# ScalarE evicts terms, transposed probabilities and the first gate ahead of the result

## The chip, the cores and the metric

The kernel runs on one core of one Trainium2 chip. The metric is device time in microseconds (us) of one execution. An execution has five engines that work beside each other and wait for each other by semaphores: TensorE (PE in the profile), VectorE (DVE), ScalarE (ACT), GpSimd (POOL) and SyncE (SP), which here issues all DMA transfers.

## The reference

Two graph attention layers run over 128 graphs of 64 nodes with 384 features, each followed by a residual and a layer norm.

```python
x = layernorm(x + L0(x, adj))
#  L0: 6 heads of 64: softmax(q k^T / 8 + mask) v, then @ Wf + bf
x = layernorm(x + L1(x, adj))
#  L1: h = x @ W (12 heads of 32), th = tanh(h)
#      attn = leaky(th.w_src + (th.w_dst)^T), masked, softmax over neighbours
#      f = elu(attn @ h + b);  gate = sigmoid(x @ H_w^T + H_b)
#      out = gate * f + (1 - gate) * x
```

## The kernel before

The 8192 nodes are cut into 32 chunks of 256 (four graphs). The work on a chunk is cut into stages, and the kernel is a software pipeline over 37 steps: in step T each engine runs, in an order written out by hand, the stage k of chunk T-k for k from -2 (load) to 4 (last layer norm and output). Steps 0 to 5 and 30 to 36 are written out; steps 6 to 29 run in a loop whose body has two steps. `on(k)` says whether chunk T-k exists. Each engine goes through its own list strictly in order and waits on semaphores; `wait(eng, s, T, on, k, per, n)` waits until the n-th of `per` signals of chunk T-k.

Products of float32 are taken as three matmuls of high and low halves (lines L877, L878, L879 of `product`), which is why ScalarE writes a high half and VectorE the low half of each operand. Transposes (`flipped`, L893) and small matmuls stand between the products.

What concerns the change, all within one step T:

- **TensorE** (step, L904 on): the q and k products of chunk T (m = 0), then the logits of the second layer of chunk T-3 (L927), which wait for s_rows; then the rest of q and k, transposes, v, scores, h, Wf; then the terms of chunk T-2 (L1003, bank 0), transposes of the second layer's probabilities of chunk T-3 (L893, a), three gate products (L877 to L879 with hw) and the second layer's attention times h (L1030). Gate product 1 waits for terms_low (L1016), since it writes the bank of the terms; gate product 2 waits for gate_out 0 (L1018); L1030 waits for the probabilities and for both halves of the result (L1022).
- **ScalarE**: `terms_high` (L558) copies the terms from PSUM to the high half; `probs1_out` (L582) copies four blocks of transposed probabilities (p1T); `gate_out` (L564) takes the tanh of one gate product; `result` (L600) scales and shifts one half of the last layer norm into `res`, and waits for s_shift2.
- **GpSimd**: `z_shift` (L455) ends the chain of the last layer norm and raises s_shift2.
- **VectorE**: `terms_low` (L732) subtracts the high half of the terms, after terms_high.
- **SP**: one queue in order. In a step it issues the loads for later chunks, then the output of chunk T-4, and then `exchange` (L316) for chunk T-2: the terms of high and low half are written to a scratch in DRAM (L322, three DMAs), SP waits until they have landed (L324), and then reads them back into sum_right (L325) and sum_left (L329, two DMAs). They feed the logits L927 of the next step.

The lines of SP that matter here, in their order:

```python
wait(sp, s_res, T, on, 4, 2, 2)               # L348
sp.dma_start(out[bass.ds(tok, C), :]..., res[i][:, :, :]).then_inc(s_out[i], 16)
if on(2):
    exchange(T, par, on, 2)                   # waits s_terms_hi, s_terms_lo, s_logit
```

and of TensorE:

```python
if on(3) and m == 0:
    wait(pe, s_rows, T, on, 3, 48, 48)        # L922
```

Of the kernel before, what the change touches and what calls it, by code (L numbers as in the profile page):

```python
# [6 lines left out]
def graph_attention_pair(nc, x_tok, x_feat, adj_heads, adj_nodes, wq, bq, wk, bk, wv, bv, wf, bf,  # L7
# [48 lines left out]
    with ctx:  # L56
# [147 lines left out]
        def rows_of(g):  # L204
            return pair[1][:, :, g * KT * N:(g + 1) * KT * N].rearrange("p h (f n) -> p h f n", n=N)
# [12 lines left out]
        def wait(eng, s, T, on, k, per, n):  # L218

            if on(k):  # L220
                eng.wait_ge(s, upto(T, k, per, n))
# [22 lines left out]
        def wait_dma(eng, sems, T, par, on, k, times=1):  # L244

            for s, v in dma_count(sems, T, par, on, k, times):
                eng.wait_ge(s, v)
# [232 lines left out]
        def _(act):  # L480
# [10 lines left out]
            def x_high(T, par, on, k=-1):  # L491

                if on(k):
                    i = (par + k) % 2
                    wait_dma(act, s_x_in, T, par, on, k)
                    wait(act, s_v, T, on, k + 2, 2, 2)
                    act.activation(xh[i][:, :, :], xt[i][:, :, :], ACT.Copy).then_inc(s_xh, 1)

            def q_out(T, par, on, m):
                if on(0):  # L500
                    wait(act, s_qk, T, on, 0, 3, m + 1)
                    wait(act, s_s0, T, on, 1, 1, 1)
                    act.activation(qT[:, m, :], bank[1 - m % 2][:, 0:C], ACT.Identity, bias=bq_col[:, m:m + 1]).then_inc(s_qk_sb, 1)  # L503

            def k_out(T, par, on, m):
                if on(0):
                    wait(act, s_qk, T, on, 0, 3, m + 1)
                    wait(act, s_s0, T, on, 1, 1, 1)
                    act.activation(kT[:, m, :], bank[1 - m % 2][:, C:2 * C], ACT.Identity, bias=bk_col[:, m:m + 1]).then_inc(s_qk_sb, 1)

            def v_out(T, par, on, g):
                if on(0):
                    wait(act, s_v, T, on, 0, 2, g + 1)
                    wait(act, s_pv0, T, on, 2, 1, 1)
                    act.activation(v[par][:, g, :], bank[g][:, 0:D], ACT.Copy).then_inc(s_v_sb, 1)

            def exp0(T, par, on):
                if on(0):
                    wait(act, s_sub0, T, on, 0, 1, 1)
                    act.activation(s0_all(par), s0_all(par), ACT.Exp).then_inc(s_exp0, 1)  # L520

            def probs0_out(T, par, on, g):
                if on(1):
                    wait(act, s_t0, T, on, 1, 1, 1)
                    wait(act, s_pv0, T, on, 2, 1, 1)
                    act.activation(p0T[:, g, :, :, :].rearrange("p h j n -> p (h j) n"), six(bank[6 + g]), ACT.Copy).then_inc(s_t0_sb, 1)

            def ctx_high(T, par, on, g):
                if on(1):
                    wait(act, s_pv0, T, on, 1, 1, 1)  # L530
                    wait(act, s_wf, T, on, 2, 2, g + 1)
                    act.activation(tokens_of(ch, g), six(bank[6 + g]), ACT.Copy).then_inc(s_ch, 1)

            def x1_high(T, par, on, g):
                if on(2):
                    wait(act, s_x1t, T, on, 2, 1, 1)
                    wait(act, s_gate, T, on, 3, 3, 3)
                    act.activation(tokens_of(x1h, g), six(bank[2 + g]), ACT.Copy).then_inc(s_x1h, 1)

            def x1_out(T, par, on, g):  # L540
                if on(2):
                    wait(act, s_x1t, T, on, 2, 1, 1)
                    wait(act, s_z, T, on, 4, 1, 1)
                    act.activation(tokens_of(x1T[par], g), six(bank[2 + g]), ACT.Copy).then_inc(s_x1t_sb, 1)

            def h_out(T, par, on, g):
                if on(2):
                    wait(act, s_h, T, on, 2, 2, g + 1)
                    wait(act, s_pv1, T, on, 4, 1, 1)
                    act.activation(h[par][:, g, :], bank[g][:, 0:D], ACT.Copy).then_inc(s_h_sb, 1)  # L550
# [13 lines left out]
            def gate_out(T, par, on, m):  # L564
                if on(2):
                    wait(act, s_gate, T, on, 2, 3, m + 1)
                    wait(act, s_gated, T, on, 4, 1, 1)
                    act.activation(gate[par][:, m, :], bank[1 - m % 2][:, 0:C], ACT.Tanh,
                                   bias=hb_half[:, m:m + 1], scale=0.5).then_inc(s_gate_sb, 1)

            def slope(T, par, on, part):
                if on(3):
                    wait(act, s_logit, T, on, 3, 2, part + 1)
                    wait(act, s_t1, T, on, 4, 2, 2)
                    act.activation(a1_half(part), logits(part), ACT.Copy, scale=ALPHA).then_inc(s_slope, 1)

            def exp1(T, par, on, part):
                if on(3):
                    wait(act, s_sub1, T, on, 3, 2, part + 1)
                    act.activation(a1_part(part), a1_part(part), ACT.Exp).then_inc(s_exp1, 1)  # L580
# [7 lines left out]
            def below_zero(T, par, on, g):  # L588
                if on(4):
                    wait(act, s_pv1, T, on, 4, 1, 1)  # L590
                    wait(act, s_u1, T, on, 5, 2, 2)
                    act.activation(tokens_of(el, g), six(bank[2 + g]), ACT.Relu,
                                   bias=b1_neg[:, :], scale=-1.0).then_inc(s_neg, 1)

            def exp_below(T, par, on):
                if on(4):
                    wait(act, s_neg, T, on, 4, 2, 2)
                    act.activation(el[:, :, :], el[:, :, :], ACT.Exp, scale=-1.0).then_inc(s_el, 1)  # L598

            def result(T, par, on, g):  # L600
                if on(4):
                    wait(act, s_shift2, T, on, 4, 1, 1)
                    wait_dma(act, s_out, T, par, on, 6)
                    act.activation(res[par][:, g, :].rearrange("p (f h n) -> p h f n", h=2, n=N), rows_of(g), ACT.Identity,  # L604
                                   bias=shift[:, g:g + 1], scale=rstd[1][:, g:g + 1]).then_inc(s_res, 1)

            def weights_high(T, par, on):
                if on(0) and not on(1):
                    for n in range(3, len(ORDER)):
                        high_half(n)  # L610
# [6 lines left out]
            def step(T, par, on):  # L617
                below_zero(T, par, on, 0)
                below_zero(T, par, on, 1)
                exp_below(T, par, on)  # L620
                q_out(T, par, on, 0)
                k_out(T, par, on, 0)
                slope(T, par, on, 0)
                slope(T, par, on, 1)
                x_high(T, par, on)
                q_out(T, par, on, 1)
                k_out(T, par, on, 1)
                q_out(T, par, on, 2)
                k_out(T, par, on, 2)
                weights_high(T, par, on)  # L630
                x1_high(T, par, on, 0)
                x1_high(T, par, on, 1)
                probs0_out(T, par, on, 0)
                x1_out(T, par, on, 0)
                x1_out(T, par, on, 1)
                v_out(T, par, on, 0)
                exp1(T, par, on, 0)
                probs0_out(T, par, on, 1)
                v_out(T, par, on, 1)
                ctx_high(T, par, on, 0)  # L640
                ctx_high(T, par, on, 1)
                exp1(T, par, on, 1)
                h_out(T, par, on, 0)
                h_out(T, par, on, 1)
                exp0(T, par, on)
                tanh(T, par, on, 0)
                tanh(T, par, on, 1)
                result(T, par, on, 0)
                result(T, par, on, 1)
                terms_high(T, par, on)  # L650
                probs1_out(T, par, on, 0, 0)
                probs1_out(T, par, on, 0, 1)
                probs1_out(T, par, on, 1, 0)
                probs1_out(T, par, on, 1, 1)
                gate_out(T, par, on, 0)
                gate_out(T, par, on, 1)
                gate_out(T, par, on, 2)

            steps(act, step)

        @block.vector
# [404 lines left out]
```

## Time and profile before

| What | Value |
|---|---|
| Median of 3 runs | 986.91 us (985.0 to 988.06) |
| The profiled execution | 987.06 us |
| Its span, first to last instruction | 984.5 us |
| Mean granted TensorE clock, of full speed | 0.965 |
| TensorE busy | 892.7 us, 91% of the span |
| VectorE, ScalarE, GpSimd busy | 727.2, 619.7, 521.8 us |

The span is cut short of the execution's time by 2.6 us that lie outside of the first and last instruction. The profile lists busy time by engine and by line, who waited for whom, and every instruction in order of time. TensorE's rows are counted from issue, so they overlap. In a row `a<-b` names the tile written and those read, the number in brackets is the idle time of that engine just before, and behind `<-` stands what ended it. SPq is SP's DMA queue; its rows are the issue of a transfer, not its flight.

### The profile page before, as it was taken

What the parts mean: (1) busy time and instruction counts of PE and PEld (TensorE: products, weight loads), DVE (VectorE), ACT (ScalarE), POOL (GpSimd) and SP (SyncE); (2) the same over time, 40 slices, a digit from 0 to 9 for tenths busy, and PEclk for the clock granted to TensorE, in tenths of its full rate; (3) what the DMA queues carried; (4) which work ended last, traced back from release to release, by engine and by line L of the source; (5) the groups of instructions that cost most, each with busy time, mean ns of one, the idle gap of its engine ahead of it and who ended that gap; (6) DMA issues with size and microseconds to landing.
All of it is one profiled execution on the core that took longest, in us unless ns stands there. A gap on an engine that the chain in (4) does not pass through costs nothing.

```text
span 984.5 us, 33474 instructions
## 1 busy us (share of the span) xinstructions
PE 892.7 (91%) x13094; PEld 809.3 (82%) x13094; DVE 727.2 (74%) x1229; ACT 619.7 (63%) x1256; POOL 521.8 (53%) x467
## 2 busy tenths in 40 slices
PE   4899999999999999999999999999999999996541
PEld 4788999888899898989898898888989898995531
DVE  2446787777888777778888787788878777886653
ACT  4345777666676776666667676666667666674442
POOL 4335655556556555565665555655655556544221
PEclk9999999999999999999999999999999999997675
DMA  7201121111111111111111111111111110100000
GB/s 206 82 22 38 40 58 57 56 56 37 36 39 51 55 55 55 55 37 37 35 55 55 55 55 55 37 36 36 55 55 55 55 55 21 39 22 4 23 21 33
DMA packets 51614, 47.40 MB, mean 48 GB/s; under 512 B 18800, under 2 KB 51440, under 8 KB 51568
## 3 DMA queue, kind: packets, MB, share of 16 engines
q1 hardware_dynamic: 51568, 46.76, 16.4%
q8 instruction: 32, 0.52, 0.2%
q14 instruction: 14, 0.11, 0.0%
HBM read 32.58 MB, written 14.16 MB: 47 GB/s over the span
## 4 chain that ended last, share of the span: by engine, by line
PE 47%; issue 21%; POOL 20%; DVE 5%; ACT 5%; DMA 0%; ACTq 0%; POOLq 0%; SPq 0%; DVEq 0%
PE pair L877 13%; PE pair L879 11%; PE pair L878 11%; POOL a L441 5%; PE pair L893 3%; POOL xl L403 3%; POOL xb L422 3%; POOL s L409 2%; POOL rstd L453 2%; PE pair L1030 2%; ACT p1T L586 2%; POOL a L446 2%; PE pair L958 2%; PE pair L927 1%; PE pair L971 1%
## 5 line engine op out<-in xcount | busy, mean ns | idle before, releaser
L441 POOL TENSOR_TENSOR a<-a,st 128x768 f32<-128x768 f32 x64 | 114.6, 1790 | 201.6 <-DVE st L759 201.6
L877 PE MATMUL pair<-xh,wq_hi 128*128 128x256 f32 x288 | 88.0, 305 | 20.4 <-POOL xl L403 13.0
L604 ACT ACTIVATE res<-pair,shift,rstd 128x384 f32<-128x384 f32 x64 | 39.6, 669 | 97.4 <-POOL shift L461 97.4
L781 DVE SCALAR_TENSOR_TENSOR u<-el,b_neg,pair 128x384 f32<-128x384 f32 x64 | 36.4, 612 | 83.2 <-ACT el L598 83.2
L877 PE MATMUL pair<-x1h,hw_hi 128*128 128x256 f32 x288 | 87.4, 304 | 10.0 <-DVE terms L735 7.7
L503 ACT ACTIVATE qT<-pair,bq_col 128x256 f32<-128x256 f32 x96 | 45.7, 476 | 72.5 <-PE pair L879 72.4
L879 PE MATMUL pair<-xh,wq_lo 128*128 128x256 f32 x288 | 81.1, 281 | 0.0
L877 PEld LDWEIGHTS pair<-xh,wq_hi 128*128 128x128 f32 x288 | 54.8, 190 | 32.0 <-issue 30.5
L878 PE MATMUL pair<-xl,wq_hi 128*128 128x256 f32 x288 | 81.0, 281 | 0.0
L877 PE MATMUL pair<-xh,wk_hi 128*128 128x256 f32 x288 | 81.0, 281 | 0.0
L878 PE MATMUL pair<-xl,wk_hi 128*128 128x256 f32 x288 | 80.7, 280 | 0.0
L879 PE MATMUL pair<-xh,wk_lo 128*128 128x256 f32 x288 | 80.7, 280 | 0.0
L878 PE MATMUL pair<-x1l,hw_hi 128*128 128x256 f32 x288 | 80.0, 278 | 0.0
L879 PE MATMUL pair<-x1h,hw_lo 128*128 128x256 f32 x288 | 79.9, 277 | 0.0
L877 PE MATMUL pair<-w_hi,x1h 128*128 128x384 f32 x192 | 70.1, 365 | 8.1 <-POOL x1l L436 8.1
L428 POOL TENSOR_TENSOR ve<-mv,eps_first 128x2 f32<-128x2 f32 x32 | 6.3, 197 | 128.8 <-DVE mv L723 128.8
L877 PE MATMUL pair<-wf_hi,ch 128*128 128x384 f32 x192 | 69.1, 360 | 2.6 <-issue 2.6
L877 PEld LDWEIGHTS pair<-x1h,hw_hi 128*128 128x128 f32 x288 | 54.0, 187 | 20.3 <-DVE terms L735 10.5
L764 DVE TENSOR_REDUCE st<-a 128x12 f32<-128x768 f32 x64 | 60.6, 947 | 13.0 <-ACT a L580 12.9
L753 DVE COPY_PREDICATED_SCALAR a<-no_edge,masked_val 128x768 f32 x64 | 70.0, 1093 | 0.1
L414 POOL TENSOR_TENSOR s<-s,st 128x768 f32<-128x768 f32 x32 | 56.5, 1765 | 24.8 <-DVE st L700 24.8
L446 POOL TENSOR_TENSOR a<-a,st 128x768 f32<-128x768 f32 x32 | 47.2, 1475 | 41.0 <-DVE st L769 40.9
(128 smaller groups left out, 3142.5 us busy)
## 6 DMA issues: line engine op xcount, KB each, us to landing
xt<-x_feat SPq DMA_DIRECT2D x32, 384.0 KB, 3.4
xtok<-x_tok SPq DMA_DIRECT2D x32, 384.0 KB, 3.2
out<-res SPq DMA_DIRECT2D x32, 384.0 KB, 2.5
terms_scratch<-terms SPq DMA_DIRECT2D x96, 16.0 KB
adj<-adj_heads SPq DMA_DIRECT2D x32, 32.0 KB, 3.1
adj<-adj_nodes SPq DMA_DIRECT2D x64, 16.0 KB, 2.7
sum_left<-terms_scratch SPq DMA_DIRECT2D x64, 12.0 KB
sum_right<-terms_scratch SPq DMA_DIRECT2D x32, 24.0 KB
```

What stands on the lines that cost most here:

```text
L403: pool.tensor_tensor(xl[i][:, :, :], xt[i][:, :, :], xh[i][:, :, :].bitcast(F32), ALU.subtract).then_inc(s_xl, 1)
L414: pool.tensor_tensor(s0_all(par), s0_all(par), stat0(par, 2), ALU.mult).then_inc(s_p0, 1)
L441: pool.tensor_tensor(a1_part(part), a1_part(part), stat1(0, part), ALU.subtract).then_inc(s_sub1, 1)
L446: pool.tensor_tensor(a1_part(1), a1_part(1), stat1(2, 1), ALU.mult).then_inc(s_p1b, 1)
L503: act.activation(qT[:, m, :], bank[1 - m % 2][:, 0:C], ACT.Identity, bias=bq_col[:, m:m + 1]).then_inc(s_qk_sb, 1)
L604: act.activation(res[par][:, g, :].rearrange("p (f h n) -> p h f n", h=2, n=N), rows_of(g), ACT.Identity, bias=shift[:, g:g + 1], scale=rs ...
L753: dve.copy_predicated(a1[:, j, :], no_edge[:, :].unsqueeze(1).broadcast_to([P, J1 // 2, C]), masked_val[:, :].unsqueeze(2).broadcast_to([P ...
L764: dve.tensor_reduce(stat1_out(1, part), a1_part(part), AX.X, ALU.add).then_inc(s_sum1, 1)
L781: dve.scalar_tensor_tensor(tokens_of(u, g), tokens_of(el, g), b1_neg1[:, :], six(bank[2 + g]), ALU.add, ALU.max).then_inc(s_u1, 1)
L877: pe.matmul(out_ap, lh, rh, start=(k == 0), stop=False)
L878: pe.matmul(out_ap, lh, rl, start=False, stop=False)
L879: mm = pe.matmul(out_ap, ll, rh, start=False, stop=(k == KT - 1))
```

## The change

In ScalarE's step the two halves of the result move from ahead of the terms to behind the first gate. Nothing else is edited.

```diff
                 tanh(T, par, on, 0)
                 tanh(T, par, on, 1)
-                result(T, par, on, 0)
-                result(T, par, on, 1)
                 terms_high(T, par, on)
                 probs1_out(T, par, on, 0, 0)
                 probs1_out(T, par, on, 0, 1)
                 probs1_out(T, par, on, 1, 0)
                 probs1_out(T, par, on, 1, 1)
                 gate_out(T, par, on, 0)
+                result(T, par, on, 0)
+                result(T, par, on, 1)
                 gate_out(T, par, on, 1)
                 gate_out(T, par, on, 2)
```

ScalarE's list in the loop, first step of the body, before, with the semaphores that each instruction waits for (thT is the tanh of h, terms the high half of the terms, p1T the probabilities):

```order
L556 ACTIVATE thT<-pair 128x6x64 [waits s_terms,s_ht]
L247 REGISTER_ALU [waits s_shift2]
L604 ACTIVATE res<-pair,shift,rstd 128x2x3x64 [waits s_out0]
L604 ACTIVATE res<-pair,shift,rstd 128x2x3x64 [waits s_out0,s_shift2]
L221 ISA [waits s_terms]
L562 ACTIVATE terms<-pair 96x256 [waits s_scratch]
L586 ACTIVATE p1T<-pair 128x384 [waits s_pv1,s_t1] x4
L221 REGISTER_ALU
L568 ACTIVATE gate<-pair,hb_half 128x256 [waits s_gated,s_gate]
```

And the same place now:

```order
L556 ACTIVATE thT<-pair 128x6x64 [waits s_terms,s_ht]
L221 ISA [waits s_terms]
L562 ACTIVATE terms<-pair 96x256 [waits s_scratch]
L586 ACTIVATE p1T<-pair 128x384 [waits s_pv1,s_t1] x4
L221 REGISTER_ALU
L568 ACTIVATE gate<-pair,hb_half 128x256 [waits s_gated,s_gate]
L247 REGISTER_ALU [waits s_shift2]
L604 ACTIVATE res<-pair,shift,rstd 128x2x3x64 [waits s_out0]
L604 ACTIVATE res<-pair,shift,rstd 128x2x3x64 [waits s_out0,s_shift2]
```

The wait for s_shift2 and the two halves of the result now stand behind six evictions that they stood ahead of.

SP's list in the loop, from the loads to the read back of the terms, is the same before and after:

```order
L305 DMA xtok<-x_tok 128x2x384
L313 DMA adj_0<-adj_nodes 64x256 [waits s_no_edge]
L349 ISA [waits s_res]
L349 DMA out<-res 128x2x384
L322 DMA terms_scratch<-terms 8x2x256 [waits s_logit,s_terms_lo,s_terms_hi]
L322 DMA terms_scratch<-terms 8x2x256 x2
L325 DMA sum_right<-terms_scratch 4x1536 [waits s_scratch]
L329 DMA sum_left<-terms_scratch 24x2x64 x2
```

Nothing moved there: the wait for the result (s_res) stands ahead of the three writes of the terms, in both kernels.

## Rows read from the trace of the kernel before

**Rows 1.** The page: busy time of each engine, share of the span, instructions.

```profile
PE 892.7 (91%) x13094; PEld 809.3 (82%) x13094; DVE 727.2 (74%) x1229; ACT 619.7 (63%) x1256; POOL 521.8 (53%) x467
```

**Rows 2.** Waits, the whole span: us in total, times, longest.

```profile
ACT res L604 <- POOL shift L461: 97.4, 32, 8.2
PE pair L877 <- DVE terms L735: 7.7, 14, 1.1
```

**Rows 3.** Timeline, ScalarE, step 4 (undisturbed): start us, us, engine, line, what.

```profile
124.90 0.38 ACT L562 ACTIVATE terms<-pair 96x256 fp32r<-96x256 f32 x1 [0.31 <-PE pair L1003]
125.40 1.64 ACT L586 ACTIVATE p1T<-pair 128x384 f32<-128x384 f32 x4
127.01 0.47 ACT L568 ACTIVATE gate<-pair,hb_half 128x256 f32<-128x256 f32 x1
```

**Rows 4.** Timeline, TensorE: first gate and logits of step 4, first gate of 5.

```profile
125.67 0.38 PE L877 MATMUL pair<-x1h,hw_hi 128*128 128x256 f32 x1
...
132.36 0.44 PE L927 MATMUL pair<-sum_right,sum_left 52*128 52x384 f32 x1
...
152.80 0.38 PE L877 MATMUL pair<-x1h,hw_hi 128*128 128x256 f32 x1
```

**Rows 5.** Timeline, TensorE: first gates and logits of steps 17 and 18 (loop).

```profile
490.13 0.38 PE L877 MATMUL pair<-x1h,hw_hi 128*128 128x256 f32 x1
...
498.46 0.44 PE L927 MATMUL pair<-sum_right,sum_left 52*128 52x384 f32 x1
...
518.91 0.38 PE L877 MATMUL pair<-x1h,hw_hi 128*128 128x256 f32 x1
...
525.95 0.44 PE L927 MATMUL pair<-sum_right,sum_left 52*128 52x384 f32 x1
...
546.43 0.38 PE L877 MATMUL pair<-x1h,hw_hi 128*128 128x256 f32 x1
```

**Rows 6.** Timeline, ScalarE: the result in step 18.

```profile
517.87 1.23 ACT L604 ACTIVATE res<-pair,shift,rstd 128x384 f32<-128x384 f32 x2 [2.71 <-POOL shift L461]
```

**Rows 7.** Timeline, SP's DMA queue, both steps: start and length of the issue.

```profile
491.34 0.42 SPq L349 DMA_DIRECT2D out<-res  x1
491.95 1.15 SPq L322 DMA_DIRECT2D terms_scratch<-terms  x3
494.53 0.25 SPq L325 DMA_DIRECT2D sum_right<-terms_scratch  x1
494.82 0.71 SPq L329 DMA_DIRECT2D sum_left<-terms_scratch  x2
...
519.27 0.42 SPq L349 DMA_DIRECT2D out<-res  x1
...
522.49 0.26 SPq L325 DMA_DIRECT2D sum_right<-terms_scratch  x1
```

**Rows 8.** Timeline, SP's DMA queue, step 31.

```profile
883.58 0.95 SPq L322 DMA_DIRECT2D terms_scratch<-terms  x3
...
886.02 0.71 SPq L329 DMA_DIRECT2D sum_left<-terms_scratch  x2
```

**Rows 9.** Timeline, TensorE: matmuls behind four of its gaps.

```profile
33.98 0.36 PE L877 MATMUL pair<-xh,wq_hi 128*128 128x256 f32 x1 [1.58 <-ACT kT L509]
...
44.31 0.41 PE L877 MATMUL pair<-wf_hi,ch 128*128 128x384 f32 x1 [2.57 <-issue]
...
888.28 0.44 PE L927 MATMUL pair<-sum_right,sum_left 52*128 52x384 f32 x1 [0.30 <-DMA sum_left<-terms_scratch]
...
920.08 0.69 PE L927 MATMUL pair<-sum_right,sum_left 52*128 52x384 f32 x1 [2.75 <-DMA sum_left<-terms_scratch]
```

**Rows 10.** Three stretches: us, busy us by engine, granted clock, DMA share, GB/s.

```profile
34.00:40.00 6.00, 6.00 (x48) 5.65 (x48) 0.32 (x2) 3.39 (x8) 5.07 (x3) 1.00 0.19 46
44.00:50.00 6.00, 4.95 (x19) 4.53 (x19) 2.72 (x5) 0.85 (x1) 1.29 (x1) 0.72 0.02 5
...
920.00:922.00 2.00, 1.92 (x15) 1.82 (x16) 1.52 (x3) 0.87 (x2) 0.00 (x0) 0.50 0.07 16
```

## The prediction

> **What bounds the kernel now.** I began with the busy times: TensorE is busy for 91% of the span, no other engine for more than 74% [rows 1], so a change counts where it makes TensorE wait or stops it from waiting. Then the list of waits: ScalarE stands 97.4 us in front of the result until GpSimd has the shift, in 32 steps, and TensorE stands 7.7 us in front of a gate product until VectorE has the low half of the terms, in 14 [rows 2]. These two belong together: the low half needs the high half, and that is queued on ScalarE behind the result. Then I took the timeline and measured each step from its first gate product, which I call the gate mark.
>
> In step 4, where nothing holds up the gates, the mark is at 125.67, the logits L927 start at 132.36 and the next mark is at 152.80: 6.69 us from mark to logits, 20.44 from logits to mark, 27.13 for a step [rows 4]. In the loop, steps 17 and 18 have marks at 490.13, 518.91 and 546.43, so 28.78 and 27.52 [rows 5]; this pair repeats, and 28.15 is the mean. From the logits to the next mark it is 20.45 and 20.48 there, the same as in step 4. So all that differs lies between mark and logits: 8.33 and 7.04 instead of 6.69.
>
> **What the change takes away.** With terms, probabilities and gate 0 ahead of the result, ScalarE can do in each loop step what it does in step 4, where the result happens to be over early: terms at -0.77 from the mark, the four probabilities from -0.27 to 1.37, gate 0 at 1.34 [rows 3, 4]. Gate products 1 and 2 then don't wait, and logits are reached at 6.69. In the half of the steps in which TensorE has come back from the loop's jump, I leave up to 0.4 us more as my estimate. If nothing else came, a pair of steps would shrink from 56.30 to about 54.7.
>
> **What it adds on ScalarE.** The result starts behind gate 0. ScalarE's evictions follow each other at 0.38 us (four in 1.64, the last lasting some 0.47) [rows 3], so it starts at 1.34 + 0.38 = 1.72 and takes 1.23 for both halves [rows 6]: done at 2.95 from the mark. GpSimd's shift is no bound: the result began at -1.04 in step 18, at once when the shift came [rows 5, 6]. L1030 waits for the result too, but is only reached after three gate products of nine matmuls; 48 such took 6.00 us [rows 10], so 27 take about 3.4, and it is reached at 3.2 to 3.4. That cover of some 0.3 us hides the result; if it were gone, L1030 would be late by what is missing. Gates 1 and 2 are moved by 1.1 us at most, and bank and gate tile are needed again only in the next step's q and k.
>
> **What it adds on SP.** Here is the price. SP goes through its list in order, and the output, which waits for the result, stands ahead of the writes of the terms. So the exchange of the terms, which the change lets ScalarE and VectorE finish earlier, must now wait for a result that is 3 us later against the mark. The chain, step by step, from the mark:
> - result done at 2.95; the output was issued 0.17 us after the result was done (517.87 + 1.23 = 519.10, issue at 519.27) [rows 6, 7]: 3.12.
> - from the output's issue to the issue of the read back, L325: 491.34 to 494.53 is 3.19, 519.27 to 522.49 is 3.22 [rows 7]: 6.31.
> - from there to the end of the last issue of L329: 494.82 + 0.71 - 494.53 is 1.00 [rows 7]: 7.31.
> - from there to the logits: in step 31 TensorE waited for just this, and went on at 888.28, 1.55 us after the issues ended at 886.73 [rows 8, 9]: 8.86. I take 8.9, with 8.5 and 9.2 as ends.
>
> The second item could be priced the other way, from the writes' own issue: in step 31, with no output just ahead, they were issued at 883.58 and sum_left's read started 2.44 later [rows 8], against 2.87 in step 17 (491.95 to 494.82) [rows 7]; that would save 0.4 us and give 8.5, my lower end. The Trainium skill ("DMA: Bandwidth & Descriptors", section "Queues, rings and completion order") says that each DMA engine takes the descriptors of one ring in order, so the small writes queue behind the output's 384 KB. That stands with the first price, and the rows of steps 17 and 18 agree, with 3.19 and 3.22 from the output on.
>
> TensorE reaches the logits at 6.69 (7.1 after the jump) and their rows come at 8.9: a new gap of 2.2 or 1.8 us in every step, in place of gate waits of some 1.2 (8.33 less 7.1) and 0.35 (7.04 less 6.69). What follows the logits is tied to them, as 20.45 was the same in all three steps, so a loop step takes 8.9 + 20.45 = 29.35 instead of 28.15. That is +1.2 us, 24 times: +28.8. Steps 4, 5 and 30 have the same chain and were undisturbed: three times 2.2 is +6.6. In steps 31 to 33 the logits already waited (2.75 us in step 32) [rows 9] and other engines are slower than TensorE; I put +2 there, between -3 and +6. Together +37.4 on 987.06, the profiled execution's own time (the median of the runs, 986.91, is 0.15 lower): 1024.5.
>
> **The clock.** TensorE's granted clock is full in the loop now, and the new gaps may change that. A gap of 1.58 us was followed by full clock from 34 to 40 us; one of 2.57 us, ahead of a dense product, ended at 44.31, and the clock was 0.72 of full on the mean from 44 to 50, though TensorE was busy for 4.95 of these 6 us; one of 2.75 us ended at 920.08 at half clock [rows 9, 10]. The mean of 0.72 over 6 us is a loss of 1.7 us of work for one such spell. My 2.2 lies between 1.58 and 2.57, a little nearer to the latter, 1.8 nearer to the former. I take a fall for all gaps of 2.2 and a third of those of 1.8, some 18 of the 27 steps: 18 x 1.7 = +30.6. That makes 1055. The ends are no fall (1024) and a fall in each step (27 x 1.7 = 45.9, so 1070).
>
> **Rivals.**
> 1. The gaps come, the clock stays: 1024. For it speaks that 1.58 us did nothing, and that dense products stand on both sides of the new gaps. Against it speaks the gap before 44.31, with products behind it as well. The Trainium skill ("TensorE: Matmul & The Clock Gate", section "Why this matters for your kernels") warns of idle gaps between bursts, but of longer ones than mine; by that rule this rival would be the likeliest. The trace disagrees, since 2.57 us is still shorter than the gap it names and a fall followed.
> 2. Faster: the terms' rows arrive before TensorE needs them, so that only the gate waits go. A loop step would take (54.26 + 0.4) / 2 = 27.35, 24 x 0.8 = 19 us less, and with step 33 and the tail, where the result stands in front of the terms and the probabilities as well, about 22 less: 965. It decides where output issue to arrival takes less than 6.69 - 3.12 = 3.6 us. Against it: the writes and reads alone, with no output ahead, took 4.70 in step 31 (883.58 to 888.28) [rows 8, 9], and 5.7 is worked out above.
> 3. No change: gaps of about 0.9 us in place of the gate waits, logits at 7.6. That needs an arrival 1.3 us earlier than 8.9, below anything in these rows.
>
> **How the numbers follow.** The forecast, gaps and falls in more than half of the steps, gets 0.55 and 1055; rival 1 gets 0.33; rival 2 0.04; rival 3 0.02; the remaining 0.06 is other slower cases, between 995 and 1017 or above 1070. The likeliest case's own range is 1040 to 1070, rival 1's 1014 to 1033 from the ends 8.5 and 9.2 of the arrival (27 x 0.4 = 11 below, 27 x 0.3 = 8 above). For 8 in 10 I take both but for the lowest edge: 1017 to 1070. Runs of this kernel tell differences of about 0.3% apart. Faster 0.04, same 0.02, slower 0.94.
>
> **What would show it.** In the profile after, ScalarE's wait for the shift is gone, its terms follow L1003 at once, and the waits of gate products for terms and gate 0 are gone. SP's output issue starts about 3.1 us behind the mark and L325 about 6.3. The list of waits has L927 behind sum_left with some 30 waits of about 2 us, 50 to 65 us in total, where it now has few. From logits to mark it is still 20.45 at full clock; where the clock falls, 1.7 more, and the clock's line in the 40 slices shows 9 and 8 in the loop instead of full. I am wrong if L927 doesn't wait for DMA in the loop, if L1030 waits for the result by more than 0.2 us, or if the chain from output to arrival is shorter than 5 us.

## The result and the profile after

The changed kernel takes 1072.7 us, median of 5 runs (1067.79 to 1076.3), against 985.0 us in the same series: 1.0883 times as long, with a 95% interval of 1.0853 to 1.0913. The forecast was slower, at 1055 us, and its range ended at 1070. The direction and the place were right; the time lies 2.7 us outside of the range. The profiled execution took 1067.79 us, its span is 1066.0 us against 984.5.

The page of the changed kernel, busy times, and the granted clock in the 40 slices (9 is nine tenths or more):

```profile
PE 925.3 (87%) x13094; PEld 846.6 (79%) x13094; DVE 728.9 (68%) x1229; ACT 622.0 (58%) x1256; POOL 515.1 (48%) x467
...
PEclk9999999998999999999999999999899999997875
```

TensorE is still the engine that sets the time [rows 1], but its share fell by 4 points: it stands still more. Its busy time rose by 33 us for the same 13094 matmuls. Both are to be explained.

The list of waits after (engine, line, what for: us, times, longest):

```profile
ACT terms L562 <- PE pair L1003: 96.4, 32, 3.2
...
PE pair L927 <- DMA sum_left<-terms_scratch: 68.1, 31, 4.3
```

ScalarE's 97.4 us in front of the result [rows 2] became 96.4 us in front of the terms: an engine off the critical path waits for TensorE now, which costs nothing. TensorE's wait for the terms' low half is gone from the list, and in its place stands a wait of the logits for their rows, in 31 steps; 13 of its 68.1 us are the last three, 4.3 each, at the tail.

ScalarE in step 17, whose first gate product starts at 528.93, in order of time:

```profile
528.25 0.38 ACT L562 ACTIVATE terms<-pair 96x256 fp32r<-96x256 f32 x1 [3.14 <-PE pair L1003]
528.67 1.64 ACT L586 ACTIVATE p1T<-pair 128x384 f32<-128x384 f32 x4
530.28 0.47 ACT L568 ACTIVATE gate<-pair,hb_half 128x256 f32<-128x256 f32 x1
530.65 1.23 ACT L604 ACTIVATE res<-pair,shift,rstd 128x384 f32<-128x384 f32 x2
```

Terms at -0.68 from the mark, gate 0 at 1.35, the result at 1.72 and done at 2.95. That answers to [rows 3] and to the 1.72 and 2.95 that were worked out.

SP's queue in the same step, start and length of each issue:

```profile
532.04 0.42 SPq L349 DMA_DIRECT2D out<-res  x1
532.57 1.15 SPq L322 DMA_DIRECT2D terms_scratch<-terms  x3
535.23 0.25 SPq L325 DMA_DIRECT2D sum_right<-terms_scratch  x1
```

The output is issued at 3.11 from the mark and L325 at 6.30, 3.19 later, as in [rows 7]. And TensorE, gate marks and logits of steps 17 and 18, which answer to [rows 5]:

```profile
528.93 0.38 PE L877 MATMUL pair<-x1h,hw_hi 128*128 128x256 f32 x1
...
537.88 0.43 PE L927 MATMUL pair<-sum_right,sum_left 52*128 52x384 f32 x1 [1.70 <-DMA sum_left<-terms_scratch]
...
559.86 0.39 PE L877 MATMUL pair<-x1h,hw_hi 128*128 128x256 f32 x1
...
568.84 0.43 PE L927 MATMUL pair<-sum_right,sum_left 52*128 52x384 f32 x1 [2.21 <-DMA sum_left<-terms_scratch]
...
590.83 0.38 PE L877 MATMUL pair<-x1h,hw_hi 128*128 128x256 f32 x1
```

The logits start 8.95 and 8.98 from the mark behind gaps of 1.70 and 2.21 us. Up to here the times and gaps of the loop that the forecast gave hold within 0.1. But from the logits to the next mark it is 21.98 and 21.99 us, where [rows 4, 5] have 20.44 to 20.48. The granted clock (the column that [rows 10] has third from the end) in step 17: up to just ahead of the logits, then two stretches behind their start, and a later part. Then two such stretches behind the logits of step 8, and three whole steps, 4, 17 and 8:

```profile
528.93:537.50 8.57, 6.84 (x145) 6.34 (x141) 4.70 (x12) 6.53 (x14) 4.46 (x4) 1.00 0.18 57
537.88:539.53 1.65, 1.65 (x10) 1.40 (x11) 0.16 (x1) 1.01 (x2) 0.00 (x0) 1.00 0.59 163
539.53:542.94 3.41, 3.41 (x18) 3.41 (x18) 3.41 (x5) 1.77 (x4) 0.00 (x0) 0.50 0.56 171
545.50:559.86 14.36, 14.25 (x213) 12.71 (x207) 11.32 (x21) 8.90 (x20) 9.84 (x10) 1.00 0.00 0
...
256.02:256.22 0.20, 0.20 (x1) 0.20 (x2) 0.00 (x0) 0.00 (x0) 0.00 (x0) 1.00 0.65 122
256.22:263.05 6.83, 6.83 (x30) 6.39 (x30) 5.31 (x7) 3.08 (x5) 0.73 (x1) 0.50 0.37 117
...
125.02:154.41 29.39, 27.11 (x413) 24.77 (x409) 22.53 (x40) 19.14 (x40) 16.02 (x14) 1.00 0.17 48
528.93:559.86 30.93, 28.70 (x414) 26.29 (x410) 22.50 (x39) 19.17 (x40) 15.86 (x14) 0.94 0.14 43
247.02:279.48 32.46, 30.12 (x414) 27.60 (x410) 22.52 (x39) 19.14 (x40) 15.86 (x14) 0.89 0.13 41
```

Behind the gap the clock is at half (1.2 GHz) for a while, which I call a spell, and then full again; the matmuls of a spell take about twice as long, which is where TensorE's additional busy time comes from. In step 17 the spell begins 1.65 us behind the start of the logits and lasts 3.41; in step 8 it begins 0.20 us behind it and lasts 6.83, two spells in a row. Step 4 has the gap and no fall: 29.39 us. Steps with one spell take 30.9, with two in a row 32.5. From mark to mark, steps 4 to 30, 26 of 27 steps have a fall, and in three of them it is double.

### The profile page after: what moved, and what is told of

The parts are those of the page before. It is cut to its first block and busy times, and to the rows that moved or that the text cites. A ratio compares the mean times of both kernels' runs of the same rounds, so it can differ in the third digit from the quotient of the medians.

```text
span 1066.0 us, 33474 instructions
## 1 busy us (share of the span) xinstructions
PE 925.3 (87%) x13094; PEld 846.6 (79%) x13094; DVE 728.9 (68%) x1229; ACT 622.0 (58%) x1256; POOL 515.1 (48%) x467
## 5 line engine op out<-in xcount | busy, mean ns | idle before, releaser
L441 POOL TENSOR_TENSOR a<-a,st 128x768 f32<-128x768 f32 x64 | 114.3, 1787 | 262.3 <-DVE st L759 262.3
L877 PE MATMUL pair<-xh,wq_hi 128*128 128x256 f32 x288 | 98.9, 343 | 20.4 <-POOL xl L403 13.0
L747 DVE TENSOR_TENSOR a<-a,pair 128x768 f32<-128x768 f32 x64 | 60.5, 946 | 54.8 <-ACT a L575 54.8
L927 PE MATMUL pair<-sum_right,sum_left 52*128 52x384 f32 x128 | 34.6, 395 | 68.1 <-DMA sum_left<-terms_scratch 68.1
L877 PEld LDWEIGHTS pair<-xh,wq_hi 128*128 128x128 f32 x288 | 65.1, 226 | 33.5 <-issue 32.0
L878 PE MATMUL pair<-xl,wq_hi 128*128 128x256 f32 x288 | 91.5, 318 | 0.0
L879 PE MATMUL pair<-xh,wq_lo 128*128 128x256 f32 x288 | 91.4, 317 | 0.0
L436 POOL TENSOR_TENSOR x1l<-x1T,x1h 128x768 fp32r<-128x768 f32 x32 | 58.9, 1842 | 50.7 <-ACT x1T L544 50.6
L575 ACT ACTIVATE a<-pair 128x768 f32<-128x768 f32 x64 | 48.4, 808 | 58.9 <-PE pair L927 58.9
L927 PEld LDWEIGHTS pair<-sum_right,sum_left 52*128 52x128 f32 x128 | 22.5, 199 | 74.3 <-issue 52.8
```

The source lines that it names most:

```text
L436: pool.tensor_tensor(x1l[:, :, :], x1T[par][:, :, :], x1h[:, :, :].bitcast(F32), ALU.subtract).then_inc(s_x1l, 1)
L441: pool.tensor_tensor(a1_part(part), a1_part(part), stat1(0, part), ALU.subtract).then_inc(s_sub1, 1)
L747: dve.tensor_tensor(a1_half(part), a1_half(part), logits(part), ALU.max).then_inc(s_lrelu, 1)
L877: pe.matmul(out_ap, lh, rh, start=(k == 0), stop=False)
L878: pe.matmul(out_ap, lh, rl, start=False, stop=False)
L879: mm = pe.matmul(out_ap, ll, rh, start=False, stop=(k == KT - 1))
```

## The experiments

The theory had two parts. First, the queue: the output stands ahead of the exchange in SP's list, so a later result makes the logits' rows late. Second, the clock: the gap that this leaves on TensorE is followed by a stretch at half clock. Rivals were that the late result costs in itself, that the steps are long for another reason than the clock, and, later, that a gap falls simply by its length.

**The queue.** On SP the exchange goes ahead of the output, in the changed kernel and, as the control, in the kernel before:

```diff
+                if on(2):
+                    exchange(T, par, on, 2)
                 if on(4):
 ...
                     sp.dma_start(out[bass.ds(tok, C), :]...
-                if on(2):
-                    exchange(T, par, on, 2)
```

> The changed kernel, with one edit on SP: the exchange of the terms is issued ahead of the output. Theory (the output, waiting for the late result, holds up the exchange in SP's list): the logits' rows come at about 5 us behind the first gate, L927 waits for no DMA in the loop, the clock stays full, a loop step takes about 27.35 us, in all 962 to 968. Rival (the late result costs in itself, through L1030 or VectorE's chain): 1060 or more, as the changed kernel.

> The kernel before, with the same edit on SP alone. Theory: there the result is over before the low half of the terms is ready, so the output holds up nothing; the gate waits stay: same as before, 983 to 988. Rival (SP's order costs in the kernel before as well, and the gain of the other run comes from SP alone): 975 or less.

Measured: 962.67 us for the changed kernel with the edit (0.9766 of the kernel before, 0.975 to 0.9782), 985.04 us for the kernel before with it (0.9994, 0.9984 to 1.0004). SP's queue, ScalarE's result and TensorE in step 16 of the first:

```profile
455.84 0.98 SPq L322 DMA_DIRECT2D terms_scratch<-terms  x3
458.02 0.26 SPq L325 DMA_DIRECT2D sum_right<-terms_scratch  x1
459.22 0.41 SPq L351 DMA_DIRECT2D out<-res  x1
...
457.34 1.23 ACT L604 ACTIVATE res<-pair,shift,rstd 128x384 f32<-128x384 f32 x2
```

```profile
455.63 0.38 PE L877 MATMUL pair<-x1h,hw_hi 128*128 128x256 f32 x1
...
462.32 0.44 PE L927 MATMUL pair<-sum_right,sum_left 52*128 52x384 f32 x1
...
482.81 0.38 PE L877 MATMUL pair<-x1h,hw_hi 128*128 128x256 f32 x1
```

The exchange starts 0.21 us from the mark, and the logits start at 6.69 and wait for nothing: 27.18 us for this step, 27.38 on the mean of the loop, where rival 2 of the forecast had 27.35. The result is done 2.94 from the mark, as late as in the changed kernel, so its lateness costs nothing in itself; that rival is out. The four corners are 986 (neither edit), 985 (SP alone), 1073 (ScalarE alone) and 963 (both): the same change on ScalarE gains 23 us with the one order on SP and costs 87 with the other, through a line of SP that it does not touch.

**The clock.** Fifteen matmuls go ahead of TensorE's wait for the rows, so that most of the gap is filled with work:

```diff
                     if on(3) and m == 0:
+                        if on(0):
+                            wait_last(pe, T, on, (s_t1_sb, 4, 2, 2), (s_s0_sb, 1, 2, 2))
+                            for f in range(15):
+                                pe.matmul(bank[4][:, 0:C], W["wq"][0][:, f % KT, 0:P], xh[par][:, f % KT, :], start=True, stop=True)
                         wait(pe, s_rows, T, on, 3, 48, 48)
```

> The changed kernel, with 15 matmuls of 128 x 128 x 256 on TensorE right ahead of its wait for the logits' rows (a product that L927 overwrites), about 1.75 us, so that the gap of 2.2 or 1.8 us is mostly filled with work and nothing comes later. Theory (the gap lets the clock fall, and a fall costs 1.7 us a step): the clock stays full in the loop, a loop step takes about 29.45 us in place of 31.14, in all 1022 to 1030. Rival (the steps are long for another reason than the clock): no shorter than the changed kernel, 1070 or more.

Measured: 1031.72 us (1.0477, 1.0457 to 1.0498). The logits of one step, one step as a whole, and the last step of the loop:

```profile
546.19 0.44 PE L931 MATMUL pair<-sum_right,sum_left 52*128 52x384 f32 x1 [0.33 <-DMA sum_left<-terms_scratch]
```

```profile
507.96:537.34 29.38, 28.86 (x428) 26.52 (x425) 22.54 (x39) 19.16 (x40) 15.87 (x14) 1.00 0.15 46
...
860.34:894.10 33.76, 30.52 (x428) 28.12 (x424) 22.63 (x40) 19.13 (x40) 15.98 (x14) 0.95 0.10 29
```

The logits are as late as in the changed kernel, but the clock stays full in 23 of the 24 steps of the loop, which take 29.35 us on the mean, and useless work on the engine that sets the time made the kernel 41 us faster. The loop's last step is the exception: TensorE stands idle in it for 3.08 us more, for which the profile shows no cause, a spell follows, and the step takes 33.76. That one step more than accounts for the 2 us by which the total lies above what was expected (1022 to 1030). The split: from 962.67 to 1031.72 are 69 us of late rows (4 of them in that one step), from there to 1072.7 are 41 us of clock. TensorE's busy time agrees: 925.3 us in the changed kernel against 880.9 with the exchange first, 44 more for the same 13094 matmuls.

With eight matmuls instead of fifteen, a gap of about 1.2 and 0.8 us is left:

> The changed kernel with 8 matmuls in place of 15 ahead of the wait for the logits' rows, so that a gap of about 1.25 or 0.85 us is left and a step is no longer than with 15. Theory A (a gap falls by its length, and those of 1.25 fell in the run with the small output): falls in half of the steps or more, 1045 or more. Theory B (what counts is how much of a stretch around the gap is idle and when it comes; 1.25 us is short of every gap that fell while nothing but dense work stood around it): no falls or few in the loop, 1026 to 1036.

Measured: 1036.28 us (1.0504, 1.048 to 1.0529), 0.3 us above the upper end of theory B. Counted from mark to mark, five of 27 steps (4 to 30) have a fall, all behind a gap of 1.17 to 1.27 us; eight others of the same length, 1.17 to 1.30, have none, and neither has a gap of 2.53 us in step 29. So the falls are few, as theory B had it, but its reason, that 1.25 us is too short, is wrong.

**The bytes ahead, and a smaller gap.** The output's transfer is cut to 16 columns, and stays where it is:

```diff
-                    sp.dma_start(out[bass.ds(tok, C), :]..., res[i][:, :, :])...
+                    sp.dma_start(out[bass.ds(tok, C), 0:16]..., res[i][:, :, 0:16])...
```

> The changed kernel, with an output transfer of 16 of the 384 columns (the rest of the output is left unwritten), at the same place in SP's list. Theory (the writes of the terms are held up by the output's bytes ahead of them): L325 comes 2.2 us after the first write's issue, some 2.7 after the output's issue instead of 3.19; the gap shrinks to about 1.75 and 1.35 us; 1011 to 1018 if the clock then stays full, up to 1056 if it still falls in every step. Rival (the time from write to landing does not depend on the output): L325 at 3.19 as now, and 1070 or more.

Measured: 1036.93 us (1.0513, 1.0478 to 1.0548), between the two ends that were named. SP's queue in step 14, the gaps in steps 13 and 14, and the clock of these two steps:

```profile
433.25 0.42 SPq L349 DMA_DIRECT2D out<-res  x1
433.78 0.98 SPq L322 DMA_DIRECT2D terms_scratch<-terms  x3
435.96 0.26 SPq L325 DMA_DIRECT2D sum_right<-terms_scratch  x1
```

```profile
408.20 0.43 PE L927 MATMUL pair<-sum_right,sum_left 52*128 52x384 f32 x1 [1.37 <-DMA sum_left<-terms_scratch]
...
438.69 0.43 PE L927 MATMUL pair<-sum_right,sum_left 52*128 52x384 f32 x1 [1.78 <-DMA sum_left<-terms_scratch]
```

```profile
430.15:459.12 28.97, 27.09 (x413) 24.75 (x410) 22.54 (x39) 19.13 (x40) 15.86 (x14) 1.00 0.12 33
399.66:430.15 30.49, 28.60 (x413) 26.21 (x409) 22.52 (x39) 19.17 (x40) 15.88 (x14) 0.94 0.12 32
```

L325 comes 2.71 us behind the output's issue instead of 3.19: the bytes ahead of the terms cost 0.48 us of each gap. And the gap of 1.37 us was followed by a fall, the longer one of 1.78 in the next step was not. Length alone does not decide: 18 of the 27 steps have a fall here.

**What decides a fall.** Eight matmuls go behind the logits, in the changed kernel and in the kernel before. They leave the gap alone and lengthen the step:

```diff
+                        if m == 1:
+                            for f in range(8):
+                                pe.matmul(b[:, 0:C], W["wq"][0][:, f % KT, 0:P], xh[par][:, f % KT, :], start=True, stop=True)
                         product(b[:, 0:C], weight("wq", fm), tokens(xh[par], xl[par], slice(0, C)))
```

> The changed kernel, with eight more matmuls of 128 x 128 x 256 (some 0.93 us, overwritten at once) behind the logits, ahead of the second q product of each step. They leave the gap ahead of the logits as it is and make a step without a fall 30.37 us long. Theory A (a gap of this length makes the clock fall each time): a loop step of 31.14 + 0.93 = 32.07, in all 1098 to 1106. Theory B (whether a gap is followed by a fall depends on when it comes, and in the changed kernel a step with a fall brings the next gap to the same point again): with another length of step the pattern breaks, half of the steps or fewer have a fall, a loop step of 30.6 to 31.2, in all 1062 to 1080, so that the added work costs little or nothing.

> The kernel before with the same eight matmuls, as the control: there is no gap ahead of the logits there, so they cost their time in each of 32 steps, by either theory: 32 x 0.93 = 30, in all 1010 to 1018.

Measured: 1095.18 us (1.1069, 1.1017 to 1.1121) for the changed kernel, outside of both theories' ranges, and 1005.06 us (1.0178, 1.0147 to 1.0208) for the control, below what was expected. Three steps in a row of the first, and the logits of the first and the third of them:

```profile
318.54:351.80 33.26, 30.93 (x422) 28.40 (x418) 22.54 (x39) 19.13 (x40) 15.86 (x14) 0.90 0.13 40
351.80:383.61 31.81, 29.59 (x421) 27.02 (x417) 22.50 (x39) 19.16 (x40) 15.87 (x14) 0.95 0.14 42
383.61:413.90 30.29, 28.03 (x422) 25.69 (x418) 22.55 (x39) 19.14 (x40) 15.86 (x14) 1.00 0.14 44
```

```profile
327.53 0.68 PE L930 MATMUL pair<-sum_right,sum_left 52*128 52x384 f32 x1 [2.23 <-DMA sum_left<-terms_scratch]
...
392.53 0.43 PE L930 MATMUL pair<-sum_right,sum_left 52*128 52x384 f32 x1 [2.15 <-DMA sum_left<-terms_scratch]
```

Two gaps of about the same length, 2.23 and 2.15 us, are followed by two spells and by none; the step between them, with a gap of 1.71, has one. Theory A, a fall for each gap of this length, is out by these rows: 9 of 27 steps have none. Theory B's first half, that it matters when the gap comes, agrees with them; its number, half of the steps or fewer and thus 1062 to 1080, failed. 18 steps have a fall, and 10 of them a double one: 28 spells against 29 in the changed kernel, so another length of step changed the pattern and saved nothing.

The start of the spell tells the double ones from the single ones. In this run and in the changed kernel all 13 double spells begin 0.25 us behind the start of the logits or earlier, and all 31 single ones 0.38 us behind it or later (steps 8 and 17 above are one of each). Why that is so, no run shows. The control was priced at 0.93 us in each step and cost 0.58 in the loop on the mean (28.17 to 28.75), 0.47 without the loop's last step, which has an idle time of 1.39 us and a spell that the kernel before doesn't have there. TensorE's waits for the terms, 14 in the kernel before, are down to one in the control, so part of the added work took the place of a wait.

**A part of the change.** Only the terms go ahead of the result (against the kernel before):

```diff
                 tanh(T, par, on, 1)
+                terms_high(T, par, on)
                 result(T, par, on, 0)
                 result(T, par, on, 1)
-                terms_high(T, par, on)
                 probs1_out(T, par, on, 0, 0)
```

> A part of the change: only the terms go ahead of the result; probabilities and gates stay behind it. Theory (each us that the result comes later against the first gate costs only once the logits' rows come after TensorE): the output is issued at about 1.2 us behind the first gate, L325 at 4.4, rows at about 7.05, just as TensorE gets there; the terms' wait is gone, a wait of some 0.5 us for gate 0 stays; a loop step of about 27.8 us, in all 972 to 980, with no fall of the clock. Rival (any result behind the terms makes the logits wait and the clock fall): 1000 or more.

Measured: 988.87 us (1.0016, 1.0006 to 1.0027): no gain, where 972 to 980 was expected, and no fall of the clock in the loop, as expected. ScalarE in one step (mark at 324.32), and TensorE's third gate product:

```profile
324.12 1.24 ACT L604 ACTIVATE res<-pair,shift,rstd 128x384 f32<-128x384 f32 x2
...
326.73 0.88 ACT L568 ACTIVATE gate<-pair,hb_half 128x256 f32<-128x256 f32 x2
```

```profile
327.30 0.38 PE L877 MATMUL pair<-x1h,hw_hi 128*128 128x256 f32 x1 [0.65 <-ACT gate L568]
```

The wait for the terms moved to the wait for gate 0, which comes at 2.41 instead of 1.35: the list of waits has 17.7 us in 31 waits for it, where the kernel before had 7.7 in 14 for the terms. The result's 1.2 us still lie ahead of gate 0; its wait for the shift is all but gone (3 waits in place of 32). The gain was shown with all six evictions ahead of the result and SP's order changed; whether probabilities and terms without gate 0 would do was not run.

## Why the prediction was right or wrong

**Right: what the change takes away.** Terms at -0.68, gate 0 at 1.35, no wait of the gate products in the loop. The run with the exchange first shows the gain alone: 23 us, where rival 2 had 22.

**Right: the chain over SP.** Result done 2.95 (forecast 2.95), output issued 3.11 (3.12), L325 6.30 (6.31), rows at 8.95 to 9.0 (8.9). L1030 did not wait in the loop. The second price for L325, from the writes' own issue, was the wrong one for this kernel and the right one for the run with the small output: there L325 comes 2.18 us behind the first write, as with the exchange first, against 2.66 in the changed kernel. That agrees with the ring order of the Trainium skill ("DMA: Bandwidth & Descriptors", section "Queues, rings and completion order"), by which the small writes stand behind the output's bytes.

**Right in the sum: the gaps.** A step with a gap and no fall takes 29.43 us: 8.98 from mark to logits, the mean of the loop, and 20.45 from there. Over the 24 steps of the loop that is 24 x 29.43 - 676.1 = +30.2, forecast +28.8. Outside of the loop +10.2, of which some 3 are falls in steps 5 and 30, so 7.2 against 8.6.

**Wrong: the count of falls.** The step that failed is "I take a fall for all gaps of 2.2 and a third of those of 1.8, some 18 of the 27 steps: 18 x 1.7 = +30.6", and with it the upper end, "a fall in each step (27 x 1.7 = 45.9, so 1070)". There were 26 steps with a fall and 29 spells, since three steps had two. In the loop they took 747.35 - 24 x 29.43 = 41.0 us for 27 spells, 1.52 each; 29 of them are 44.1 against 30.6. With the gaps that makes 30.2 + 7.2 + 44.1 = 81.5, the difference of the spans. So the count was too low and the price of one, 1.7, a little too high; the second error hid part of the first. The reasoning by the gap's length was the flaw: it took 1.58 and 2.57 us as ends between which a limit had to lie. The experiments show gaps of 1.2 to 1.4 with a fall and gaps of 2.2, and one of 2.53, without.

The double spells were in no case of the forecast, and the number of spells seems to vary from run to run: the profiled run, with 1067.79 us and thus inside the range, had a mean clock of 0.923, and the four others, 1072 to 1076 us, 0.915 to 0.918. A mean clock lower by 0.005 to 0.008 over 1070 us is 5 to 9 us, my estimate of what more spells took there; they are longer by 4.5 to 8.5. At 1.52 each, the 45.9 us of the upper end pay for 30 spells, and a few more than the 29 of the profiled run are enough to pass it. The forecast had such a case only in the 0.06 that remained.

**The rule on the clock.** Rival 1 was the likeliest by the Trainium skill ("TensorE: Matmul & The Clock Gate", section "Why this matters for your kernels"), which warns of longer idle gaps than these. The trace disagrees with it: 26 steps fell behind gaps of 1.7 to 2.4 us between dense products.

What stays open is by what rule a gap is followed by a fall or not. In the changed kernel nearly every gap is, at a step of 30.9 us; with another length of step the gaps are followed by none, one or two. That the gap's length alone does not decide is shown, and that the moment at which a spell begins tells double from single; that the moment also decides whether one comes at all fits the rows, but no run moved a gap in time and left all else alone.

## What to carry to other kernels

When an instruction is moved later, look at what waits for it on the queues that the change does not touch: here a store that waited for the moved result stood in one in-order list ahead of a small exchange on the critical path, and reordering that list turned a loss of 88 us into a gain of 23. A new gap on TensorE is to be priced twice, once as time and once as clock, and the second can be nearly as large as the first: here 1.5 us of clock for a gap of 1.7 to 2.4 us. The cheap test for it is to fill the gap with work that is thrown away.

## What the runs showed of the hardware

- Gaps of 1.2 to 2.4 us on TensorE between dense products were followed by a stretch at 1.2 GHz that cost about 1.5 us each, but not always: gaps of 2.15 us without a fall and 2.23 with two stand 65 us apart in one run. Fifteen matmuls in the gap kept the clock full in 23 of the 24 steps of the loop.
- In steps 4 to 30 of four runs the stretch at 1.2 GHz began from 1.5 us ahead of the logits' start to 2.2 us after it; wherever it began no later than 0.25 us after it, and only there, it was of double length.
- A 384 KB store issued 0.5 us ahead delayed the landing of 48 KB on the same queue by 0.48 us: 2.66 us from the first write's issue to that of the read that waits for it, 2.18 with a store of 16 KB or with none just ahead.
